# A graph layer on four worker cores: the last columns of the own rows in eighths instead of quarters

## The chip, the cores and the metric

The kernel runs on the 8 cores of one Trainium2 chip. Each core has its own engines (TensorE for matrix products, VectorE, ScalarE, GpSimd, and SyncE, whose queue issues most loads) and its own fast memory; the big matrix lies in device memory. The odd cores are the workers and compute everything. The even cores run a filler (`IDLE_PASSES` copies over their own memory) and touch no data of the result. The metric is the device time of the slowest core in microseconds. The kernel before took 707.41 us, the median of 3 runs (706.68 to 707.58).

## The reference

`x` is 8192 x 256, `adj` 8192 x 8192, `W` 256 x 256, all float32.

```python
h = max(layernorm(x), 0)            # per row, no scale or shift
deg = adj.sum(axis=1)
dis = (deg + 1e-8) ** (-0.5)
a_norm = dis[:, None] * adj * dis[None, :]
out = x + (a_norm @ h) @ W.T + b
```

A worker owns 2048 rows of the result. For them it needs `adj[own, :]` transposed (as the moving operand of the products), every row of `h`, and `dis` of all 8192 rows: `dis` of its own rows on the left and of all rows on the right. A row's degree needs all 8192 entries of that row.

## The kernel before, in words

**Tiles.** Rows come in tiles of 128. A worker has 16 own tiles and 48 others (`OTHERS`), and its 2048 result rows are four quarters of 512 (`QUARTERS`, `BANK`), one accumulator of 512 columns for each quarter and each half of the 256 features (`acc`).

**Rows.** For each other tile n the whole 128 x 8192 block of `adj` is loaded once, in three loads (`THIRDS`) into three slots of `row_sb`, only to be summed: ScalarE sums the first half of each load (L459), VectorE the second (L517); VectorE adds up the parts (`degree`, L522); GpSimd raises it to -0.5 (`power`, L642); ScalarE multiplies tile n of the normalised `x` by it (`scale`, L465). From then on TensorE may use tile n. A load waits until the load three before it has been summed (`load_rows`).

**Chunks.** The transposed own part comes in 128 chunks of two tiles by 512 columns (512 KB). Each goes to one of 35 slots (`AT_SLOTS`) and is used twice: TensorE multiplies it (`products`, L393), and GpSimd adds it to `at_sum` (`add_chunk`, L638, one add for each tile). When all chunks of a quarter have been added, `own_degrees` on VectorE turns the column sums into the degrees of the quarter's own rows: a transpose (L573), a reduction (L577), 16 small copies (L582), a last reduction (L587). GpSimd takes the power (`power_own`, L658), ScalarE scales the four own tiles (`scale_own`, L488). Only then can TensorE use these own tiles.

**The last four other tiles** (`LATE`) are multiplied by `W` at the start, scaled at the end (L469) and added after everything else (`late_products`, L432).

**The end.** After the last product of a quarter ScalarE and VectorE take its accumulators out (`evict`, L482 and L594), TensorE multiplies them by `W` (`times_w`, L416 and L420), then come the late products, then VectorE multiplies by `dis_own` and adds `x` plus bias (L626), and the result is stored. `x` for this (`x_back`, L370) is loaded into chunk slots in the middle of the row loads, at step 38.8, and GpSimd adds the bias to it last of all (L689).

**What sets the order.** Every instruction has a step, a number that counts row tiles: row load q stands at its tile number plus the share loaded (`LOAD_STEP`), a chunk at the number computed from `QUARTER_BEGINS` and `QUARTER_ENDS`, a product at the later of its tile's and its chunk's step (`UNITS`). Each engine's list (`LOAD_ORDER`, `ACT_ORDER`, `DVE_ORDER`, `POOL_ORDER`) is sorted by step once, and each engine runs its list strictly in order. A chunk goes to the slot whose last use in the product order is earliest (`in_slots`), and its load waits for that use (`wait_for_slot`, L311). In the trace one product call of float32 shows as two matrix instructions.

## Time and profile before

| | before |
|---|---|
| time, median of 3 runs | 707.41 us (706.68 to 707.58) |
| profiled execution: its time, its span | 707.89 us, 706.5 us |
| spans of the workers, cores 1, 3, 5, 7 | 705.3, 705.1, 704.1, 706.5 us |
| spans of the even cores | 648.2 to 648.6 us |
| busy share: TensorE, GpSimd, VectorE, ScalarE | 76%, 55%, 51%, 34% |
| device memory read, and mean rate over the span | 279.31 MB, 398 GB/s |
| SyncE queue waiting on ScalarE's row sums | 410.2 us |
| SyncE queue waiting for chunk slots (on TensorE's products) | 105.2 us |

Times of the trace are microseconds from the start of the span. The span runs from the first to the last instruction of a core; the run's time is 1.4 us longer. The page and the answers below are of core 7, the slowest. The shares of busy time are averages over the whole run; which engine is waited for changes along it, so most rows below are pieces of time order.

### The profile page before, as it was taken

The numbers are of one execution on the slowest core, as the hardware profiler recorded it, in microseconds if no ns is written. First come the engines' busy times: TensorE is split into PE (matmuls) and PEld (weight loads), VectorE is DVE, ScalarE is ACT, GpSimd is POOL, SyncE is SP. The second block draws the span as 40 slices with busy tenths as digits, with TensorE's granted clock in tenths as the row PEclk, the third lists the DMA queues.
The fourth block names the chain that finished last, engine by engine and source line by source line (L and its number), as shares of the span: only waits on it lengthen the run. The fifth ranks groups of instructions, "written<-read, shape, count | busy, mean of one in ns | idle before, by whom it ended". The sixth has DMA issues, their size and how long they took to land.

```text
span 706.5 us, 6110 instructions; the slowest of 8 cores (648.2 to 706.5 us)
## 1 busy us (share of the span) xinstructions
PE 533.6 (76%) x1184; PEld 245.0 (35%) x1184; DVE 358.1 (51%) x510; ACT 242.4 (34%) x369; POOL 385.9 (55%) x352
## 2 busy tenths in 40 slices
PE   1858768778657565454569688699859999999997
PEld 0423223223223222222234233244324444444686
DVE  4455455455344453655273744765257545544543
ACT  2334333334223232323242223423234224445540
POOL 3543553552766757697969786466864770100014
PEclk9986877887768888888779989899988999999999
DMA  8999999999999999999999999999999999999973
GB/s 308 421 420 421 421 420 420 420 418 419 416 420 419 419 417 421 416 418 418 417 382 420 417 423 380 402 398 422 416 386 422 407 398 361 418 423 422 400 270 119
DMA packets 45542, 281.83 MB, mean 399 GB/s; under 512 B 5056, under 2 KB 5184, under 8 KB 27200
## 3 DMA queue, kind: packets, MB, share of 16 engines
q1 hardware_dynamic: 42624, 276.19, 95.6%
q10 hardware_dynamic: 2880, 5.24, 2.0%
q8 instruction: 10, 0.16, 0.1%
q14 instruction: 28, 0.23, 0.1%
HBM read 279.31 MB, written 2.10 MB: 398 GB/s over the span
## 4 chain that ended last, share of the span: by engine, by line
DMA 49%; PE 30%; DVE 9%; POOL 7%; issue 4%; ACT 1%; SPq 0%; DVEq 0%; POOLq 0%; ACTq 0%
DMA row_sb<-rows 43%; PE acc L393 24%; DMA at<-turned 6%; POOL at_sum L638 5%; DVE sums L517 5%; PE acc L432 3%; PE acc L420 2%; DVE parts L582 1%; DVE at L626 1%; ACT row_sb L459 1%; POOL dis_own L658 0%; POOL rstd L648 0%; DMA xs<-x_others 0%; PE acc L416 0%; DVE stats L530 0%
## 5 line engine op out<-in xcount | busy, mean ns | idle before, releaser
L393 PE MATMUL acc<-at,xs 128*128 128x512 f32 x704 | 367.6, 683 | 146.1 <-ACT xs L465 146.1
L638 POOL TENSOR_TENSOR at_sum<-at_sum,at 128x512 f32<-128x512 f32 x256 | 323.8, 1265 | 106.5 <-DMA at<-turned 79.9
L517 DVE TENSOR_REDUCE sums<-row_sb 128x1 f32<-128x1408 f32 (+1 forms) x146 | 226.6, 1555 | 300.3 <-DMA row_sb<-rows 300.0
L459 ACT ACTIVATE row_sb<-row_sb 128x1408 f32<-128x1408 f32 (+1 forms) x146 | 193.3, 1324 | 301.0 <-DMA row_sb<-rows 300.9
L393 PEld LDWEIGHTS acc<-at,xs 128*128 128x128 f32 x704 | 152.8, 222 | 358.8 <-issue 358.8
L393 PE MATMUL acc<-at,hd_own 128*128 128x512 f32 x256 | 115.4, 606 | 7.4 <-ACT hd_own L488 5.9
L642 POOL TENSOR_TENSOR dis<-dege,mhalf 128x1 f32<-128x1 f32 x48 | 26.7, 557 | 163.0 <-DVE dege L522 163.0
L393 PEld LDWEIGHTS acc<-at,hd_own 128*128 128x128 f32 x256 | 49.5, 195 | 71.6 <-issue 71.6
L465 ACT ACTIVATE xs<-xs,dis 128x256 f32<-128x256 f32 x44 | 22.4, 508 | 109.9 <-POOL dis L642 109.9
L542 DVE TENSOR_SCALAR xs<-xs,mv,rstd 128x256 f32<-128x256 f32 x48 | 40.8, 856 | 2.9 <-POOL rstd L648 2.9
L648 POOL TENSOR_TENSOR rstd<-vare,mhalf 128x2 f32<-128x2 f32 x24 | 16.9, 704 | 24.0 <-DVE vare L537 24.0
L432 PE MATMUL acc<-hW,at 128*128 128x256 f32 x128 | 27.8, 379 | 0.0
L459 ACT ACTIVATION_READ_ACCUMULATOR row_sb<-row_sb 128x1 f32 x146 | 27.2, 186 | 0.0
L432 PEld LDWEIGHTS acc<-hW,at 128*128 128x128 f32 x128 | 24.3, 190 | 3.3
L530 DVE BATCH_NORM_STATS2 stats<-xs 128x6 f32<-128x256 f32 x48 | 18.1, 418 | 5.8 <-DMA xs<-x_others 5.3
L561 DVE TENSOR_SCALAR hd_own<-hd_own,own_mv,own_rstd 128x256 f32<-128x256 f32 x16 | 16.9, 1089 | 0.1
L582 DVE COPY parts<-folded 32x4 f32<-32x4 f32 x64 | 12.0, 187 | 2.3
L522 DVE TENSOR_REDUCE dege<-sums 128x1 f32<-128x11 f32 x48 | 7.9, 165 | 8.7 <-ACT row_sb L459 4.2
L488 ACT ACTIVATE hd_own<-hd_own,dis_own 128x256 f32<-128x256 f32 x16 | 6.8, 496 | 15.9 <-POOL dis_own L658 15.9
L537 DVE TENSOR_SCALAR vare<-mv 128x2 f32<-128x2 f32 x24 | 9.7, 405 | 4.5 <-DVE mv L533 4.4
L626 DVE SCALAR_TENSOR_TENSOR at<-acc,dis_own,at 128x256 f32<-128x256 f32 x16 | 6.9, 480 | 9.6 <-PE acc L432 9.6
L407 PE MATMUL acc<-wT,hd_own 128*128 128x256 f32 x16 | 6.3, 575 | 5.6 <-ACT hd_own L497 5.6
(37 smaller groups left out, 99.3 us busy)
## 6 DMA issues: line engine op xcount, KB each, us to landing
row_sb<-rows SPq DMA_DIRECT2D x95, 1344.0 KB, 11.9
row_sb<-rows SPq DMA_DIRECT2D x48, 1408.0 KB, 11.3
at<-turned SPq DMA_DIRECT2D x128, 512.0 KB, 12.8
xs<-x_others ACTq DMA_DIRECT2D x20, 256.0 KB, 8.0
hd_own<-x_own SPq DMA_DIRECT2D x4, 512.0 KB, 14.2
at<-x_own SPq DMA_DIRECT2D x4, 512.0 KB, 4.9
out<-at SPq DMA_DIRECT2D x8, 256.0 KB, 2.1
xs<-x_others SPq DMA_DIRECT2D x4, 256.0 KB, 3.8
```

Of the source, the lines that this page charges most:

```text
L393: last = pe.matmul(acc[h][a][:, :], scaled[:, h * T:(h + 1) * T], at[:, s, j, :], start=(k == FIRST_OF_QUARTER[a]), stop=(k == LAST_OF_QUA ...
L432: last = pe.matmul(acc[g][a][:, j * FD:(j + 1) * FD], at[:, s, t % 2, m * T:(m + 1) * T], hW[:, i, :], start=False, stop=(i == LATE - 1 an ...
L459: nc.scalar.activation(row_piece(q), row_piece(q), ACT.Copy, accum_out=row_sum(q)).then_inc(act_summed, 1)
L465: nc.scalar.activation(hd(n), hd(n), ACT.Relu, scale=dis[:, n:n + 1]).then_inc(hd_ready, 1)
L517: nc.vector.tensor_reduce(row_sum(q), row_piece(q), AX_X, ALU.add).then_inc(dve_summed, 1)
L530: nc.vector.bn_stats(stats[:, j, :], xs[:, g % GROUP_SLOTS, j, :]).then_inc(stats_done, 1)
L542: nc.vector.tensor_scalar(hd(n), hd(n), mv[:, i % 2, j, 0:1], rstd[:, i % 2, j:j + 1], ALU.subtract, ALU.mult).then_inc(x_normed, 1)
L561: nc.vector.tensor_scalar(own_hd(m), own_hd(m), own_mv[:, m, 0:1], own_rstd[:, m:m + 1], ALU.subtract, ALU.mult).then_inc(own_normed, 1)
L582: nc.vector.tensor_copy(parts[to * QUADRANT:(to + 1) * QUADRANT, b, :, of], folded[of * QUADRANT:(of + 1) * QUADRANT, :].rearrange("p (m q ...
L638: nc.gpsimd.tensor_tensor(columns, columns, at[:, s, j, :], ALU.add).then_inc(chunk_added, 1)
L642: nc.gpsimd.tensor_tensor(dis[:, n:n + 1], dege[:, n:n + 1], mhalf[:, 0:1], ALU.pow).then_inc(dis_ready, 1)
L648: nc.gpsimd.tensor_tensor(rstd[:, g % 2, :], vare[:, :], mhalf[:, 0:GROUP], ALU.pow).then_inc(rstd_ready, 1)
```

## The change

- **Parts.** The own rows are no longer finished in four quarters but in six parts (`PARTS`): tiles 0 to 3, 4 to 7, then four pairs of tiles, 8-9, 10-11, 12-13, 14-15. Each part has its own `own_degrees`, `power_own` and `scale_own`. Its chunks all lie ahead of a step of its own: the steps at which parts end (`PART_ENDS`) are 12.5, 28.8, 32.9, 34.8, 36.9 and 39.0, where quarters ended at 23.8, 29.2, 34.8 and 38.0.
- **Chunks.** For the later columns of the third and fourth quarters, chunks are four tiles by 256 columns instead of two by 512. There are still 128 chunks of 512 KB, 16 of them of the new shape. GpSimd makes four adds of 256 columns of such a chunk; TensorE makes products of 256 columns.
- **Slots.** 36 slots in `at`, and from the step at which the second quarter's sums have been taken the first half of `at_sum` serves as a 37th. The room comes from `wT` and `dege`, which lose their own tiles (`W` is loaded a second time, at step 44, into `blocks`), and from narrower row slots (`THIRDS`).
- **The end.** `x_back` is loaded behind the last row (`BACK_STEP` 48.5). The last row's last third comes in three loads of 1024, 1024 and 672 columns into chunk slots (`END_SLOT`) instead of row slots. The second half of `times_w`'s operand for the first two quarters goes to a chunk slot too (`AGG_SLOTS` 3).
- **Smaller moves.** `x` tiles of the others are asked for at 2.3 steps ahead instead of 2.8, own `x` tiles of the last two quarters 2.5 ahead of their quarter's first part.

The core of the diff; of each table of steps one line stands, the rest of the moves follow from it.

```diff
-THIRDS = (2816, 2688, 2688)
-THIRD_FIRST = (0, 2816, 5504)
+THIRDS = (2736, 2736, 2720)
+THIRD_FIRST = (0, 2736, 5472)
+END_WIDTHS = (512, 512, 336)
...
-QUARTER_BEGINS = (12.7, 20.2, 31.5, 36.9)
-QUARTER_ENDS = (23.8, 29.2, 34.8, 38.0)
+PARTS = ((0, 4), (4, 4), (8, 2), (10, 2), (12, 2), (14, 2))
+PART_BEGINS = (7.0, 18.3, 31.3, 33.1, 34.5, 37.4)
+PART_ENDS = (12.5, 28.8, 32.9, 34.8, 36.9, 39.0)
...
+for _e, (_first, _count) in enumerate(PARTS):
+    _a = _first // QUARTER_TILES
+    _begin, _end = PART_BEGINS[_e], PART_ENDS[_e]
+    _opens = _first % QUARTER_TILES == 0
+    if _opens:
+        _pairs = [2 * p for p in range(PAIRS) if 2 * p + ON_TIME < _end]
+        CHUNKS += [(n + ON_TIME + 0.2 * _a, "other", n, 2, _first, QUARTER_TILES) for n in _pairs]
+        if _a:
+            load_between(PART_ENDS[_e - 1] + 0.9, _end - 0.1,
+                         [("own", m, 2, QUARTER_TILES * c, QUARTER_TILES)
+                          for m in range(_first - QUARTER_TILES, _first, 2) for c in range(_a, QUARTERS)])
+        _from = 2 * len(_pairs)
+    if _count == QUARTER_TILES:
+        _rest = [("other", n, 2, _first, QUARTER_TILES) for n in range(_from, OTHERS, 2)]
+        _held = [("own", m, 2, _first, QUARTER_TILES) for m in range(_first, OWN_TILES, 2)]
+    else:
+        _rest = []
+        if _opens and (OTHERS - _from) % 4:
+            _rest.append(("other", _from, 2, _first, QUARTER_TILES))
+            _from += 2
+        _fours = range(_from, OTHERS, 4)
+        if not _opens:
+            CHUNKS += [(n + ON_TIME, "other", n, 4, _first, _count) for n in _fours if n + ON_TIME < _end]
+            _fours = [n for n in _fours if n + ON_TIME >= _end]
+        _rest += [("other", n, 4, _first, _count) for n in _fours]
+        _held = [("own", m, 4, _first, _count) for m in range(QUARTER_TILES * _a, OWN_TILES, 4)]
+    load_between(_begin, _end, _rest + _held)
...
+AT_SLOTS = 36
+SUM_SLOT = AT_SLOTS
...
+        elif SUM_SLOT not in held and i >= first_in_sum_slot and last[i] < NEVER:
+            s = SUM_SLOT
+        else:
+            s = min((s for s in held if s != SUM_SLOT or last[i] < NEVER), key=lambda s: last[held[s]])
...
-BACK_STEP = [38.8 + 0.1 * i for i in range(QUARTERS)]
...
+BACK_STEP = [48.5 + 0.1 * i for i in range(QUARTERS)]
+BIAS_STEP = 44.0
+ADD_STEP = [48.5 + 0.1 * i for i in range(QUARTERS)]
...
-    + [(BIAS_STEP, 4, "bias", 0)]
+    + [(BIAS_STEP, 4, "bias", 0), (BIAS_STEP, 4, "w", 0)]
...
-    + [(QUARTER_STEP[b] + POWER_LAG, 4, "power_own", b) for b in range(QUARTERS)])
+    + [(PART_STEP[e] + POWER_LAG, 4, "power_own", e) for e in range(len(PARTS))]
+    + [(ADD_STEP[i], 5, "bias", a) for i, a in enumerate(FINAL_QUARTERS)])
...
+                if q >= END_FROM:
+                    i = (q - END_FROM) // 2
+                    wait_for_slot(sp, END_SLOT[i])
+                    source = rows[n, len(THIRDS) - 1, :, first - THIRD_FIRST[-1]:first - THIRD_FIRST[-1] + 2 * width]
+                    sp.dma_start(slot(END_SLOT[i])[:, 0:2 * width], source).then_inc(end_loaded[i], 16)
+                    return
...
-                for j in range(2):
-                    pool.wait_ge(chunk_added, 2 * c + j)
-                    nc.gpsimd.tensor_tensor(columns, columns, at[:, s, j, :], ALU.add).then_inc(chunk_added, 1)
+                for j in range(tiles):
+                    pool.wait_ge(chunk_added, ADDED[c] + j)
+                    nc.gpsimd.tensor_tensor(columns, columns, chunk_tile(c, j), ALU.add).then_inc(chunk_added, 1)
```

What this does to GpSimd's list, around the powers of other tiles 31 and 32 (`dis`; these two are the first and the last row in each piece). Before:

```order
L642 TENSOR_TENSOR dis<-dege,mhalf 128x1
L638 TENSOR_TENSOR at_sum<-at_sum,at 128x512 x2
L648 TENSOR_TENSOR rstd<-vare,mhalf 128x2
L638 TENSOR_TENSOR at_sum<-at_sum,at 128x512 x6
L642 TENSOR_TENSOR dis<-dege,mhalf 128x1
```

and now:

```order
L754 TENSOR_TENSOR dis<-dis,mhalf 128x1
L744 TENSOR_TENSOR at_sum<-at_sum,at 128x512 x2
L744 TENSOR_TENSOR at_sum<-at_sum,at 128x256 x12
L760 TENSOR_TENSOR rstd<-vare,mhalf 128x2
L744 TENSOR_TENSOR at_sum<-at_sum,at 128x512 x2
L744 TENSOR_TENSOR at_sum<-at_sum 128x256 x4
L754 TENSOR_TENSOR dis<-dis,mhalf 128x1
```

Eight adds of 512 columns have become four of 512 and sixteen of 256; the last four read a chunk that lies in `at_sum`.

TensorE's list in its last stretch of products, from the products before the third quarter's own tiles to the last product (`hd_own` is an own tile, `xs` another's; a call counts once here and twice in the trace). Before:

```order
L393 MATMUL acc<-at,xs 128x512 x16
L393 MATMUL acc<-at,hd_own 128x512 x28
L393 MATMUL acc<-at,xs 128x512 x8
L393 MATMUL acc<-at,hd_own 128x512 x4
L393 MATMUL acc<-at,xs 128x512 x16
L393 MATMUL acc<-at,hd_own 128x512 x32
L393 MATMUL acc<-at,xs 128x512 x48
```

and now, from own tiles 12 and 13 on:

```order
L482 MATMUL acc<-at,hd_own 128x512 x8
L482 MATMUL acc<-at_sum,hd_own 128x256 x4
L482 MATMUL acc<-at,hd_own 128x256 x8
L482 MATMUL acc<-at,xs 128x512 x4
L482 MATMUL acc<-at,xs 128x256 x4
L482 MATMUL acc<-at,xs 128x512 x6
L482 MATMUL acc<-at,xs 128x256 x4
L482 MATMUL acc<-at,xs 128x512 x2
L482 MATMUL acc<-at,hd_own 128x256 x4
L482 MATMUL acc<-at,hd_own 128x512 x8
L482 MATMUL acc<-at_sum,hd_own 128x256 x4
L482 MATMUL acc<-at,hd_own 128x256 x12
```

The blocks of 28 and 32 calls on own tiles are gone: own tiles now come in blocks of 14 to 18 full-width calls' worth between the products of others.

## Rows read from the trace of the kernel before

**Rows 1.** The page: head, GB/s in 40 slices, one kind of load.

```profile
span 706.5 us, 6110 instructions; the slowest of 8 cores (648.2 to 706.5 us)
...
GB/s 308 421 420 421 421 420 420 420 418 419 416 420 419 419 417 421 416 418 418 417 382 420 417 423 380 402 398 422 416 386 422 407 398 361 418 423 422 400 270 119
...
at<-x_own SPq DMA_DIRECT2D x4, 512.0 KB, 4.9
```

**Rows 2.** Stretches: busy us (count) by engine; clock, DMA share, GB/s.

```profile
365.00:375.00 10.00, 10.00 (x25) 4.47 (x24) 6.21 (x7) 4.32 (x8) 9.14 (x8) 1.00 0.95 363
450.00:460.00 10.00, 9.68 (x16) 4.18 (x17) 6.65 (x10) 6.04 (x11) 3.71 (x4) 0.68 0.99 379
582.00:590.00 8.00, 8.00 (x20) 3.52 (x19) 7.43 (x21) 4.09 (x9) 1.01 (x1) 1.00 0.89 321
620.00:640.00 20.00, 20.00 (x48) 8.89 (x47) 9.63 (x8) 9.46 (x14) 1.10 (x2) 1.00 1.00 422
```

**Rows 3.** TensorE in order of time: start, us, instruction, count, [idle before].

```profile
528.98 10.10 PE L393 MATMUL acc<-at,xs 128*128 128x512 f32 x16 [5.70 <-ACT xs L465]
539.43 24.27 PE L393 MATMUL acc<-at,hd_own 128*128 128x512 f32 x56 [0.36 <-ACT hd_own L488]
...
581.41 7.10 PE L393 MATMUL acc<-at,xs 128*128 128x512 f32 x16 [0.54 <-ACT xs L465]
588.35 27.63 PE L393 MATMUL acc<-at,hd_own 128*128 128x512 f32 x64
```

**Rows 4.** The chain that ended last: start, us, engine, line, count.

```profile
657.18 0.32 PE acc L416
...
675.11 21.60 PE acc L432 x100
...
703.33 0.39 DVEq L691
```

**Rows 5.** GpSimd in order of time, columns as in rows 3.

```profile
439.72 5.48 POOL L638 TENSOR_TENSOR at_sum<-at_sum,at 128x512 f32<-128x512 f32 x4
...
494.94 0.62 POOL L642 TENSOR_TENSOR dis<-dege,mhalf 128x1 f32<-128x1 f32 x1 [2.44 <-DVE dege L522]
495.52 16.75 POOL L638 TENSOR_TENSOR at_sum<-at_sum,at 128x512 f32<-128x512 f32 x12
...
574.60 5.49 POOL L638 TENSOR_TENSOR at_sum<-at_sum,at 128x512 f32<-128x512 f32 x4 [1.94 <-DMA at<-turned]
580.05 0.56 POOL L642 TENSOR_TENSOR dis<-dege,mhalf 128x1 f32<-128x1 f32 x1
```

**Rows 6.** VectorE in order of time, columns as in rows 3.

```profile
444.23 3.90 DVE L582 COPY parts<-folded 32x4 f32<-32x4 f32 x16
...
580.26 0.71 DVE L573 STREAM_TRANSPOSE blocks<-at_sum 128x512 f32<-128x512 f32 x1 [2.96 <-POOL at_sum L638]
...
581.93 3.07 DVE L582 COPY parts<-folded 32x4 f32<-32x4 f32 x16
...
644.97 0.17 DVE L522 TENSOR_REDUCE dege<-sums 128x1 f32<-128x11 f32 x1
...
687.09 0.17 DVE L522 TENSOR_REDUCE dege<-sums 128x1 f32<-128x11 f32 x1 [0.23 <-ACT row_sb L459]
```

**Rows 7.** GpSimd by line: count | busy us, mean ns | idle before.

```profile
L638 POOL TENSOR_TENSOR at_sum<-at_sum,at 128x512 f32<-128x512 f32 x256 | 323.8, 1265 | 106.5 <-DMA at<-turned 79.9 <-POOL at_sum L638 0.8
...
L689 POOL TENSOR_TENSOR at<-at,blocks 128x1024 f32<-128x1024 f32 x4 | 9.3, 2350 | 0.0
```

**Rows 8.** ScalarE in order of time, columns as in rows 3.

```profile
586.53 1.71 ACT L488 ACTIVATE hd_own<-hd_own,dis_own 128x256 f32<-128x256 f32 x4 [3.91 <-POOL dis_own L658]
...
645.98 0.51 ACT L465 ACTIVATE xs<-xs,dis 128x256 f32<-128x256 f32 x1 [1.25 <-POOL dis L642]
```

**Rows 9.** The loading queue in order of time, columns as in rows 3.

```profile
574.13 0.33 SPq L370 DMA_DIRECT2D at<-x_own  x1
...
583.50 3.76 SPq L370 DMA_DIRECT2D at<-x_own  x3
```

More of the change, by code:

```diff
@@ L46 @@
     if _n == OTHERS - 1:
-        _widths[4:] = [THIRDS[2] // 4] * 2 + [THIRDS[2] // 8] * 4
+        _widths[4:] = [_w for _w in END_WIDTHS for _ in range(2)]
     LOADS_OF.append(range(len(LOADS), len(LOADS) + len(_widths)))
@@ L82, with load_between @@
-CHUNKS.sort()
-QUARTER_STEP = [max(step for step, _, _, of in CHUNKS if of == a) for a in range(QUARTERS)]
-TURN_LAG, POWER_LAG, SCALE_LAG, PRODUCT_LAG = 0.3, 0.4, 0.5, 0.5
+def load_between(begin, end, chunks):
+    for i, chunk in enumerate(chunks):
+        CHUNKS.append((begin + (end - begin) * (i + 1) / len(chunks), *chunk))
+for _e, (_first, _count) in enumerate(PARTS):
[25 more added lines that the diff above has]
+    load_between(_begin, _end, _rest + _held)
@@ L87, with in_part @@
+CHUNKS.sort()
+ADDED = [0]
+for _chunk in CHUNKS:
+    ADDED.append(ADDED[-1] + _chunk[3])
+def in_part(c, e):
+    _, _, _, _, first, count = CHUNKS[c]
+    return first < PARTS[e][0] + PARTS[e][1] and PARTS[e][0] < first + count
+PART_LAST = [max(c for c in range(len(CHUNKS)) if in_part(c, e)) for e in range(len(PARTS))]
+PART_STEP = [CHUNKS[c][0] for c in PART_LAST]
+TURN_LAG, POWER_LAG, SCALE_LAG, PRODUCT_LAG = 0.3, 0.4, 0.5, 0.4
 UNITS = []
 LATE_CHUNK = {}
-for _c, (_step, _kind, _p, _a) in enumerate(CHUNKS):
-    for _j in range(2):
-        _t = 2 * _p + _j
+for _c, (_step, _kind, _tile, _tiles, _first, _count) in enumerate(CHUNKS):
+    for _j in range(_tiles):
+        _t = _tile + _j
@@ L92 @@
         if _kind == "other" and _t >= LATE_FROM:
-            LATE_CHUNK[_t, _a] = _c
+            for _m in range(_first, _first + _count):
+                LATE_CHUNK[_t, _m] = _c
             continue
-        _known_at = _t + 1 if _kind == "other" else QUARTER_STEP[_t // QUARTER_TILES] + PRODUCT_LAG
+        _known_at = _t + 1 if _kind == "other" else PART_STEP[part_of(_t)] + PRODUCT_LAG
         UNITS.append((max(_known_at, _step + 0.1), _c, _j))
@@ L123, in in_slots @@
     return out
-AT_SLOTS = 35
-AGG_SLOTS = 2
-NEVER = len(UNITS)
-_slots = in_slots([LAST_OF_CHUNK.get(c, NEVER) for c in range(len(CHUNKS))] + [NEVER] * (AGG_SLOTS + QUARTERS), AT_SLOTS)
+_slots = in_slots([LAST_OF_CHUNK.get(c, NEVER) for c in range(len(CHUNKS))] + [NEVER] * (AGG_SLOTS + QUARTERS + len(END_WIDTHS)),
+                  sum(step < PART_STEP[HALF_PARTS - 1] + 0.6 for step, *_ in CHUNKS))
 AT_SLOT = _slots[:len(CHUNKS)]
 AGG_SLOT = _slots[len(CHUNKS):len(CHUNKS) + AGG_SLOTS]
-BACK_SLOT = _slots[len(CHUNKS) + AGG_SLOTS:]
+BACK_SLOT = _slots[len(CHUNKS) + AGG_SLOTS:len(CHUNKS) + AGG_SLOTS + QUARTERS]
+END_SLOT = _slots[len(CHUNKS) + AGG_SLOTS + QUARTERS:]
 GROUP = 2
@@ L365, in _ @@
                 elif what == "bias":
-                    sp.wait_ge(quadrants_folded, QUARTERS)
+                    sp.wait_ge(products_done, max(LAST_OF_TILE["other", n] for n in X_TILES[GROUPS - GROUP_SLOTS]) + 1)
                     sp.dma_start(b_sb, bias).then_inc(b_loaded, 16)
+                elif what == "w":
+                    sp.wait_ge(quadrants_folded, len(PARTS))
+                    sp.dma_start(wT, w_turned).then_inc(w_loaded, 16)
                 else:
@@ L721 @@
         turned_own = adj[own].T
-        others = np.concatenate([turned_own[own0 + OWN:], turned_own[:own0]]).reshape(PAIRS, 2, T, QUARTERS, BANK)
-        mine = turned_own[own].reshape(OWN_PAIRS, 2, T, QUARTERS, BANK)
-        turned = np.stack([(others if kind == "other" else mine)[p, :, :, a].transpose(1, 0, 2)
-                           for _, kind, p, a in CHUNKS])
+        of_kind = {"other": np.concatenate([turned_own[own0 + OWN:], turned_own[:own0]]), "own": turned_own[own]}
+        turned = np.stack([
+            of_kind[kind][tile * T:(tile + tiles) * T, first * T:(first + count) * T].reshape(tiles, T, count * T)
+            .transpose(1, 0, 2).reshape(T, tiles * count * T) for _, kind, tile, tiles, first, count in CHUNKS])
         by_row = np.concatenate([adj[own0 + OWN:], adj[:own0]]).reshape(OTHERS, T, N)
```

212 lines of the change are left out of this document (120 added, 92 removed).

## The prediction

> **What bounds the kernel now.** I read the page first. It shows two things that nearly fill the run. The loads move about 420 GB/s from the second slice to the 38th, with dips to 380, 361 and the like between slices 20 and 34 [rows 1]; and TensorE is busy to the end. The average (TensorE 76%) does not say which of the two the end waits for, so the chain of waits comes next: its last part is TensorE alone, the products with `W` from 657.18, the late products, a short tail to 703.33 [rows 4]. Then TensorE in order of time, to see when it last waited for anything: 5.70 us before 528.98, 0.36 us before 539.43, 0.54 us before 581.41, nothing after that [rows 3]. So from 539.43 on the end is TensorE's remaining work. That work can be checked against the program's order: 272 matrix instructions of products stand from the first own tile of the third quarter on; an instruction takes 0.43 us there (64 in 27.63 us, granted clock 1.00 [rows 2, 3]); 272 x 0.43 = 117.0, plus 0.5 of waiting gives 657.0, and the trace has 657.18 [rows 4].
>
> Against this stands the row side. Tile 43, the last whose products belong in this stretch, was scaled at 645.98 + 0.51 = 646.5 [rows 8]. Its 16 instructions need 6.9 us, so with no backlog products would end at 653.4. The backlog is 657.2 - 653.4 = 3.8 us. Its origin is the order: 64 instructions on the own tiles of the fourth quarter stand in one block at 588.35, behind a degree that exists only from 586.53 [rows 3, 8]. So both sides must move for the end to move by more than 3.8 us.
>
> **The change part by part.**
>
> *`x` for the result behind the last row.* Four loads of 0.52 MB leave the row stretch ahead of tile 43: 2.10 MB at 422 GB/s [rows 2] are 5.0 us. They also waited for chunk slots with row loads queued behind them: the first went at 574.13, the other three only from 583.50 [rows 9], and in 582 to 590 the rate was 321 instead of 422 [rows 2], 8 x 101/422 = 1.9 us. Together 6.9 us earlier for tile 43.
>
> *Six parts instead of four quarters.* Each costs VectorE a wait for the last adds, a transpose, a reduction and 16 copies. Alone the copies take 3.07 us; the whole from the transpose at 580.26 to the first scaled tile is 6.3 us [rows 6, 8]. In that time VectorE sums no row and the row slots fill up. The price in transfer shows after the first two quarters: 363 GB/s over 10 us (1.4 us lost) and 379 over 10 us (1.0) [rows 2]. Two more at 1.2 each: 2.4 us later. Transpose and reduction halve in width, so less is possible; nothing is the lower end, and the upper is the 1.9 us dip of 582 to 590 for each, 3.8. I keep 2.4. Tile 43 is then scaled at 646.5 - 6.9 + 2.4 = 642.0, and its products end at 648.9 at the earliest.
>
> The small copies are where a rule could speak against the change. At the second quarter they started while an add of GpSimd was running (439.72, 5.48 us long) and took 3.90 us [rows 5, 6], 0.8 more than at 581.93, where the adds had ended. The Trainium skill, "SBUF — State Buffer" (section "Who interferes with whom"), says that a VectorE copy in a two-port mode and a GpSimd instruction lock each other out for a whole instruction. The trace agrees so far as these 0.8 us show. By the rule alone each copy could wait for an add, 16 x 1.27 = 20 us for a part; nothing near that is in the rows. In my sum the 0.8 us counts for the rival below.
>
> *Parts of two tiles: what is late next on TensorE.* By the order, 176 instructions' worth (a call of 256 columns counts half) stand from the first product of own tiles 12 and 13 on, 75.7 us. When are these tiles ready? The last chunk they need stands 230.3 MB into the loads; the last chunk of the fourth quarter before stood at 234.9 MB. 4.6 MB are 10.9 us. That chunk's adds began at 574.60 [rows 5], so here at 563.7; two adds of 1.41 us (the spacing in the run of twelve, (16.75 - 1.27)/11 [rows 5, 7]) give 566.5, and 6.3 us for the degrees 572.8. 572.8 + 75.7 = 648.5. Own tiles 14 and 15 stand at 239.1 MB, 4.2 MB later than the old last chunk but with the 2.1 MB of `x` and its stall no longer between later rows; ready near 596.5, with 112 instructions left (48.2 us): 644.7, no bound. So the row side (648.9) and the own tiles (648.5) come out together, and the old blocks of 28 and 32 calls no longer stand in a row.
>
> *TensorE further back.* From the first product of other tile 32 on, 320 instructions' worth are left, 137.6 us. Before, the power of tile 32 began at 494.94 with 2.44 us of idle time ahead of it [rows 5]. Now 1.0 MB more stands ahead of it (2.4 us), and GpSimd has more to do between the powers of tiles 31 and 32, which needs the next price.
>
> *Adds of 256 columns.* The trace has none. Below it is half of 1265 ns, above it the whole. Between 512 columns (1265) and 1024 (2350) [rows 7] the slope is 2.12 ns a column, which puts 256 columns at 722 ns; with the 0.14 us between two adds 0.87 us. I take that, since two rows on one line carry it, though the 1024 row reads a repeated operand. Four adds of 512 and sixteen of 256 with one power of the variance are then 4 x 1.41 + 16 x 0.87 + 0.9 = 20.4 us, and the 7.5 MB loaded in that step take 17.8 us: a lag of 2.6 us. Tile 32 is ready near 496.5 + 2.4 + 2.6 = 501.5. After a stop TensorE is slower for a while: 16 instructions took 10.10 us at 528.98 instead of 6.9 [rows 3], and a stretch with a stop has a granted clock of 0.68 [rows 2]. So 501.5 + 137.6 + 3.2 = 642.3. That is below 648.5 and leaves room for about 6 us of short waits. In all, the 64 narrow adds cost GpSimd 64 x 0.87 - 32 x 1.41 = 10.6 us more, hidden behind loads except for this lag.
>
> *Narrow products.* 256 columns take 0.217 us in the late products (100 in 21.60 us [rows 4]), half of 0.43, so TensorE's total stays.
>
> *The other edits.* 37 slots instead of 35 and the earlier first part take away waits for slots; while the loads run at 420 GB/s such a wait costs nothing, and the gain is within the dips that I leave as they were. The second load of `W`, 0.26 MB, is 0.6 us for rows 44 to 47 only. The three last loads no longer wait for row slots. Row 47's degree stood at 687.09 [rows 6]; 6.9 and about 1.5 earlier, 2.4 and 0.6 later, is 681.7, and its late products are asked for only after three quarters of them, near 689. That cover is 6 us wide.
>
> *`x` at the end, the wait that is added.* The loads land behind the last row: row 47 near 681, four times 1.24 us more. Single loads took 4.9 us [rows 1], so the first is there by 683.5 and the last by about 687. GpSimd then adds the bias four times 2.35 us [rows 7], 683.5 to 692.9. VectorE needs the last of them near 695. The cover is 2 us; beyond that each microsecond counts in full.
>
> **Sum.** Products end at 648.9 at the earliest; I add half of the 3.2 us of one more such slow start between parts and take 650.5. That is 657.2 - 650.5 = 6.7 us earlier. What follows is unchanged in length (46.1 us to 703.33 [rows 4], and the rest of the span). The profiled execution took 707.89 us, 0.48 above the median of the runs: 707.89 - 6.7 - 0.48 = 700.7 us.
>
> **Rivals.**
>
> *A. A larger gain.* The two more degree passes stall nothing, no slow start falls in the last stretch, and own tiles 12 and 13 come 2 us earlier with the rest: tile 43 is scaled at 639.6, products end at 646.5, 10.7 us earlier than 657.2, 696.7. For it: half-width transposes. Against: each quarter left a dip.
>
> *B. A smaller gain, VectorE.* The copies are slowed at every part by 0.8 us or wait longer for adds, and rows lose 3.8 instead of 2.4 us and another microsecond at each of the last parts: 703.5.
>
> *C. A smaller gain, the end.* `x` lands 5 us later than reckoned (in the middle of the rows its like took that long because of the queue): GpSimd ends at 697.9, 3 us beyond need, 703.7.
>
> *D. Slower: GpSimd.* If an add of 256 columns costs as much as one of 512, 1.41 with its gap, the sixteen adds before tile 32 cost 8.6 us more, and its power comes near 508.6. From there to the power of tile 38 stand 14 wide adds, 44 narrow ones and 10.5 us of powers: 58 x 1.41 + 10.5 = 92.3, so 600.9. With 132 instructions left (56.8 us) and 1.2 us to scale, products end at 658.9, and VectorE, waiting for parts, holds up rows besides: 1.7 us slower at least, near 711. It decides from about 1.2 us an add. Against it: the line through two rows.
>
> *E. No change.* The backlog only moves: a part between 8 and 13 comes as late as the third quarter did (539.43), with as much behind it. 707.
>
> **How the numbers follow.** Forecast (699 to 703) 0.55, A 0.13, B 0.10, C 0.08, D 0.08, E 0.06. Less than 0.2% (1.4 us) can't be told from no change. Faster: forecast, A, B, C = 0.86; same: E = 0.06; slower: D = 0.08. The forecast's own range is 699 to 703. From 696.5 to 706 the range takes in A, B and C and leaves out D and E and a little below.
>
> **What would show it.** Right: tile 43 scaled near 642; products end near 650.5, with TensorE's last waits short and in front of own tiles 12, 13 or an other tile; a 256-column add near 0.72 us; no dip like that of 582 to 590; GpSimd's last bias add over before VectorE's last quarter. Wrong: a narrow add above 1.1 us, the power of tile 38 later than before, VectorE waiting for the bias at the end, or loads well under 420 GB/s after a part.

## The result, and the profile after

The changed kernel takes 699.56 us, the median of 4 runs (699.12 to 700.15), the kernel before in the same comparison 707.25 us (706.68 to 707.58): a ratio of 0.9893, 95% interval 0.9875 to 0.991. Between the two profiled executions the span falls from 706.5 to 697.7 us. The slowest worker is core 5, with spans of 696.5, 696.5, 697.7 and 696.8 us on the four workers; the rows of the changed kernel are of core 5.

The page of the changed kernel: head, GB/s by slice, the chain by engine, the loads of `x` at the end.

```profile
span 697.7 us, 6474 instructions; the slowest of 8 cores (666.4 to 697.7 us)
...
GB/s 311 423 419 424 421 417 418 422 418 419 416 422 328 415 423 423 419 420 421 419 424 421 419 419 421 367 411 418 420 420 418 400 418 390 351 426 425 427 414 166
...
DMA 57%; POOL 15%; DVE 12%; PE 7%; issue 6%; SPq 1%; ACT 0%; POOLq 0%; DVEq 0%; ACTq 0%
...
at<-x_own SPq DMA_DIRECT2D x4, 512.0 KB, 12.1
```

The many small dips of the second half of [rows 1] have become four deep ones: 328, 367, 390 and 351 GB/s. TensorE in order of time (start, us, instruction, count, [idle before]), which answers to [rows 3]:

```profile
502.90 9.52 PE L482 MATMUL acc<-at,xs 128*128 128x512 f32 x16 [6.54 <-ACT xs L563]
513.97 8.83 PE L482 MATMUL acc<-at,hd_own 128*128 128x512 f32 x24 [1.54 <-ACT hd_own L587]
...
538.01 10.56 PE L482 MATMUL acc<-at,hd_own 128*128 128x512 f32 x32 [0.84 <-ACT hd_own L587]
...
571.66 7.11 PE L482 MATMUL acc<-at,hd_own 128*128 128x512 f32 x16 [0.76 <-ACT hd_own L587]
...
613.03 27.70 PE L482 MATMUL acc<-at,xs 128*128 128x512 f32 x92
641.33 7.12 PE L482 MATMUL acc<-at,xs 128*128 128x512 f32 x24 [0.59 <-ACT xs L563]
648.38 0.38 PE L506 MATMUL acc<-zeros 1*128 1x512 bf16 x1
```

Where TensorE never waited after 581.41 before, it now waits 0.59 us for tile 43 and has nothing left but that tile's products. The two sides lie so close that the profile of a second run of the same kernel shows no wait behind own tiles 12 and 13 at 572.14, and its products end at 648.26. Here and below, products end where TensorE's next instruction starts: 648.38 now, 657.11 before (the chain of waits, as in [rows 4], has 648.45 and 657.18). They end 8.7 us earlier, and this is the whole gain in span: from there to the end of the span it is 49.3 and 49.4 us (697.7 - 648.38, 706.5 - 657.11). The medians differ by less, 7.7 us: the profiled execution before took 707.89 us, 0.64 above the median of 707.25, the one after 699.12 us, 0.44 below its own.

GpSimd in order of time, which answers to [rows 5]: the powers of tiles 32 and 43 (`dis`), then the power of row 47 and the bias adds.

```profile
498.27 3.32 POOL L744 TENSOR_TENSOR at_sum<-at_sum 128x256 f32<-128x256 f32 x4
501.55 0.55 POOL L754 TENSOR_TENSOR dis<-dis,mhalf 128x1 f32<-128x1 f32 x1
...
639.98 0.55 POOL L754 TENSOR_TENSOR dis<-dis,mhalf 128x1 f32<-128x1 f32 x1 [9.58 <-DVE dis L624]
...
680.02 0.55 POOL L754 TENSOR_TENSOR dis<-dis,mhalf 128x1 f32<-128x1 f32 x1 [8.56 <-DVE dis L624]
680.54 9.28 POOL L750 TENSOR_TENSOR at<-at,xs 128x1024 f32<-128x1024 f32 x4
```

GpSimd by form (count | busy us, mean ns | idle before), which answers to [rows 7]:

```profile
L744 POOL TENSOR_TENSOR at_sum<-at_sum,at 128x512 f32<-128x512 f32 x222 | 281.3, 1267 | 90.1 <-DMA at<-turned 66.6 <-POOL at_sum L744 1.1
L744 POOL TENSOR_TENSOR at_sum<-at_sum,at 128x256 f32<-128x256 f32 x60 | 43.6, 726 | 10.3 <-DMA at<-turned 2.7
```

Stretches of the changed kernel (busy us (count) by engine; clock, DMA share, GB/s), the first, second, fourth, fifth and last place where the degrees of a part are taken (below: a degree pass), and one where rows alone are loaded; they answer to [rows 2]:

```profile
215.00:225.00 10.00, 7.05 (x13) 3.22 (x14) 7.64 (x12) 4.95 (x10) 6.61 (x6) 0.70 0.72 259
440.00:450.00 10.00, 10.00 (x21) 4.37 (x20) 9.46 (x21) 4.82 (x10) 4.22 (x4) 0.85 0.87 335
...
540.00:550.00 10.00, 10.00 (x32) 5.89 (x31) 7.09 (x10) 3.38 (x5) 6.82 (x8) 1.00 0.96 380
565.00:575.00 10.00, 9.24 (x26) 4.67 (x25) 7.08 (x23) 3.67 (x6) 4.38 (x7) 1.00 1.01 407
590.00:600.00 10.00, 10.00 (x32) 5.89 (x31) 7.29 (x19) 4.34 (x9) 1.25 (x2) 1.00 0.79 302
620.00:640.00 20.00, 20.00 (x71) 13.10 (x70) 9.78 (x8) 9.63 (x14) 1.13 (x3) 1.00 1.02 426
```

Against about 421 GB/s the first, second and last pass lose 3.8, 2.0 and 2.8 us of transfer, roughly two to three times what I had read from [rows 2]; the fourth and fifth lose 1.0 and 0.3, and around the third, 505 to 515, the rate is 415. Two engines' rows show what stands still in a pass. ScalarE in order of time, at the first part and at the last, and at tile 43 ([rows 8] before):

```profile
217.30 1.71 ACT L587 ACTIVATE hd_own<-hd_own,dis_own 128x256 f32<-128x256 f32 x4 [8.34 <-POOL dis_own L771]
...
593.32 0.51 ACT L587 ACTIVATE hd_own<-hd_own,dis_own 128x256 f32<-128x256 f32 x1 [3.04 <-POOL dis_own L771]
...
640.67 0.51 ACT L563 ACTIVATE xs<-xs,dis 128x256 f32<-128x256 f32 x1 [1.26 <-POOL dis L754]
```

VectorE's small copies at the first, third and last part ([rows 6] before):

```profile
211.68 4.08 DVE L685 COPY parts<-folded 32x4 f32<-32x4 f32 x16
...
506.06 5.97 DVE L685 COPY parts<-folded 32x2 f32<-32x2 f32 x16
...
589.09 3.03 DVE L685 COPY parts<-folded 32x2 f32<-32x2 f32 x16
```

Not only VectorE stops summing rows during a degree pass. ScalarE too stands in its list at the scaling of the own tiles and waits for the power, 8.34 and 3.04 us here. Both row engines stand still together, the row slots fill, and the loading queue stops.

The copies took 4.08 us where GpSimd was still adding (two adds, 210.54 to 213.21) and 3.03 us with GpSimd idle; their width makes no difference, as copies of four columns take 3.07 us alone ([rows 6]). The Trainium skill, "SBUF — State Buffer" (section "Who interferes with whom"), has a VectorE instruction in a two-port mode and a GpSimd instruction lock each other out for a whole instruction. The trace agrees: all of the 1 us lies in a single copy, which stood beside an add of 1.26 us that had begun at 211.95:

```profile
212.06 1.17 DVE L685 COPY parts<-folded 32x4 f32<-32x4 f32 x1
```

The other fifteen took 0.16 to 0.17 us. One add in progress holds up one copy, not sixteen; in the pass at 506.06, where adds ran through most of it, five adds each held up one copy (1.15 us once and 0.64 to 0.65 four times), and the sixteen took 5.97 us.

The waits of the loading queue on engines (us in total, times, longest):

```profile
SPq L422 <- ACT row_sb L557: 462.4, 134, 8.2
SPq L422 <- DVE sums L619: 41.1, 17, 8.6
...
SPq L388 <- PE acc L482: 12.0, 7, 4.9
```

Its wait for chunk slots, 105.2 us before, is down to 12.0. The longest waits of its row loads, 8.2 and 8.6 us, are for the sums of the two row engines.

### The profile page after: what moved, and what is told of

The parts are those of the page before. It is cut to its first block, busy times and chain, and to the rows that moved or that the text cites. A ratio compares the mean times of both kernels' runs of the same rounds, so it can differ in the third digit from the quotient of the medians.

```text
span 697.7 us, 6474 instructions; the slowest of 8 cores (666.4 to 697.7 us)
## 1 busy us (share of the span) xinstructions
PE 522.9 (75%) x1280; PEld 259.0 (37%) x1280; DVE 361.2 (52%) x548; ACT 241.8 (35%) x369; POOL 392.2 (56%) x386
## 4 chain that ended last, share of the span: by engine, by line
DMA 57%; POOL 15%; DVE 12%; PE 7%; issue 6%; SPq 1%; ACT 0%; POOLq 0%; DVEq 0%; ACTq 0%
DMA row_sb<-rows 45%; POOL at_sum L744 15%; DMA at<-turned 11%; DVE sums L619 8%; PE acc L525 3%; PE acc L512 2%; DVE parts L685 2%; PE acc L482 2%; DVE at L732 1%; DMA xs<-x_others 0%; POOL rstd L760 0%; PE acc L506 0%; DVE blocks L675 0%; DVE folded L679 0%; DVE xs L644 0%
## 5 line engine op out<-in xcount | busy, mean ns | idle before, releaser
L482 PE MATMUL acc<-at,xs 128*128 128x512 f32 (+1 forms) x752 | 357.9, 636 | 146.9 <-ACT xs L563 146.9
L744 POOL TENSOR_TENSOR at_sum<-at_sum,at 128x512 f32<-128x512 f32 (+1 forms) x282 | 324.8, 1152 | 100.4 <-DMA at<-turned 69.4
L619 DVE TENSOR_REDUCE sums<-row_sb 128x1 f32<-128x1368 f32 x143 | 224.7, 1574 | 288.0 <-DMA row_sb<-rows 288.0
L557 ACT ACTIVATE row_sb<-row_sb 128x1368 f32<-128x1368 f32 x143 | 191.6, 1340 | 265.0 <-DMA row_sb<-rows 264.6
L482 PE MATMUL acc<-at,hd_own 128*128 128x512 f32 (+1 forms) x280 | 107.9, 538 | 9.3 <-ACT hd_own L587 9.3
L754 POOL TENSOR_TENSOR dis<-dis,mhalf 128x1 f32<-128x1 f32 x48 | 26.5, 553 | 111.0 <-DVE dis L624 111.0
L685 DVE COPY parts<-folded 32x2 f32<-32x2 f32 (+1 forms) x96 | 21.7, 226 | 3.4
L512 PE MATMUL acc<-blocks,at 128*128 128x256 f32 x48 | 13.2, 396 | 0.0
L663 DVE TENSOR_SCALAR hd_own<-hd_own,own_mv,own_rstd 128x256 f32<-128x256 f32 x16 | 11.0, 733 | 0.7 <-POOL own_rstd L764 0.7
L624 DVE TENSOR_REDUCE dis<-sums 128x1 f32<-128x11 f32 x48 | 7.9, 165 | 5.8 <-DVE sums L619 0.9
## 6 DMA issues: line engine op xcount, KB each, us to landing
at<-x_own SPq DMA_DIRECT2D x4, 512.0 KB, 12.1
```

The lines of the kernel that those rows point to most:

```text
L482: last = pe.matmul(acc[h][a][:, at_column:at_column + T * CHUNKS[c][5]], scaled[:, h * T:(h + 1) * T], chunk_tile(c, j), start=(k == FIRST ...
L512: pe.matmul(acc[g][a][:, j * FD:(j + 1) * FD], agg(h, a)[:, m * T:(m + 1) * T], wT[:, h, :], start=False, stop=False)
L557: nc.scalar.activation(row_piece(q), row_piece(q), ACT.Copy, accum_out=row_sum(q)).then_inc(act_summed, 1)
L619: nc.vector.tensor_reduce(row_sum(q), row_piece(q), AX_X, ALU.add).then_inc(dve_summed, 1)
L685: nc.vector.tensor_copy(parts[to * QUADRANT:(to + 1) * QUADRANT, first:first + count, of], folded[of * QUADRANT:(of + 1) * QUADRANT, 0:QUA ...
L744: nc.gpsimd.tensor_tensor(columns, columns, chunk_tile(c, j), ALU.add).then_inc(chunk_added, 1)
```

## The experiments

Each was compared with the kernel before on its own chip; ratios are to that kernel, with 95% intervals. The kernel before had medians of 707.25 to 708.09 us in these comparisons, so the ratios are the safer figures where two rows lie close.

| kernel | median us | ratio | products end (slowest core) | power of tile 43 |
|---|---|---|---|---|
| before | 707.25 | 1 | 657.11 | 645.28 |
| changed | 699.56 | 0.9893 (0.9875 to 0.991) | 648.38 | 639.98 |
| changed, `x` in the middle | 702.63 | 0.9938 (0.9914 to 0.9961) | 651.57 | 641.72 |
| before, `x` at the end | 707.76 | 0.9999 (0.9987 to 1.001) | 656.86 | 642.29 |
| changed, four parts | 717.49 | 1.0144 (1.0128 to 1.0161) | 664.57 | 645.27 |
| ScalarE helps | 698.71 | 0.9871 (0.9847 to 0.9896) | 648.57 | 640.16 |
| the same, scaled later | 698.17 | 0.9862 (0.9844 to 0.9879) | 647.83 | 635.32 |
| dear narrow adds | 708.92 | 1.0024 (1.0006 to 1.0042) | 657.72 | 649.31 |
| 35 slots | 704.40 | 0.9967 (0.9945 to 0.999) | 653.24 | 644.68 |
| first part late | 697.71 | 0.9854 (0.9835 to 0.9873) | 646.87 | 638.47 |
| both | 698.13 | 0.9856 (0.984 to 0.9873) | 647.42 | 635.10 |
| both, one scaling earlier | 698.57 | 0.9871 (0.9852 to 0.9891) | 647.32 | 635.60 |

The changed kernel again, beside "both", and the one with the first part late again, beside the last:

> The changed kernel as it is, timed beside the one above on the same chip: 699.6 within 0.7, ratio to before 0.989.

699.06 us, ratio 0.9874 (0.9858 to 0.989).

> The kernel with the first part late alone, beside the one above on the same chip: ratio to before 0.9854 as in its first run, 697.7; products end near 646.9.

697.88 us, ratio 0.9863 (0.9843 to 0.9883). So one kernel's ratio moves by 0.001 to 0.002 between two comparisons, and smaller differences than that are not read below.

**`x` back in the middle.**

```diff
-BACK_STEP = [48.5 + 0.1 * i for i in range(QUARTERS)]
+BACK_STEP = [39.3 + 0.1 * i for i in range(QUARTERS)]
```

> The changed kernel, with only x for the result loaded among the row loads again (steps 39.3 to 39.6). Theory R (the end now hangs on the row loads: TensorE waits for tile 43 and everything after it is fixed work): 2.10 MB at 422 GB/s go ahead of tile 43, 5.0 us, and up to 2 us more if the loads wait for slots, so 704.6 to 706.5, TensorE's products end near 653.5. Rival T (the end hangs on TensorE's backlog and the own tiles, as before the change): 699.6 as it was, products end at 648.4.

702.63 us. TensorE's last products, and a stretch (columns as above):

```profile
643.07 8.57 PE L482 MATMUL acc<-at,xs 128*128 128x512 f32 x24 [2.74 <-ACT xs L563]
651.57 0.38 PE L506 MATMUL acc<-zeros 1*128 1x512 bf16 x1
...
590.00:600.00 10.00, 10.00 (x32) 5.91 (x32) 5.60 (x10) 3.36 (x5) 0.70 (x1) 1.00 1.01 418
```

Tile 43's power is 1.7 us later, and after the longer wait its 24 instructions take 8.57 instead of 7.12 us: 3.2 us together, the whole difference in where products end. The 1.45 us are this core's: on the other three workers they took 7.12 or 7.13 us after waits of 2.33 to 2.74, and the products end at 649.56 to 650.62. Tile 43's delay is 1.7 and not 5 to 7 because the same ten microseconds, 590 to 600, now carry 418 GB/s instead of 302: a load of `x` needs no row slot, so it runs while no row is summed. Moved to the end, `x` leaves that hole empty, 10 x 116/421 = 2.8 us of it.

**`x` at the end, in the kernel before.**

```diff
-BACK_STEP = [38.8 + 0.1 * i for i in range(QUARTERS)]
+BACK_STEP = [48.5 + 0.1 * i for i in range(QUARTERS)]
```

> The kernel before, with only x for the result loaded behind the last row (step 48.5). Theory R and parts together: rows come about 7 us earlier, but the last quarter's four own tiles are ready no earlier (last chunk 234.9 MB into the loads, ready at 586.5, 160 instructions left, 68.8 us), so products end at 655.3 at best: 1.9 us faster at most, 705.3 to 707.4. Rival X (the whole gain is the moved x): 699.6 to 700.5.

707.76 us where 705.3 to 707.4 was expected: no change. The stretch of the dip and the end of the products:

```profile
582.00:590.00 8.00, 8.00 (x20) 3.60 (x19) 7.35 (x20) 4.08 (x9) 1.01 (x1) 1.00 0.39 130
```

```profile
656.86 0.39 PE L416 MATMUL acc<-zeros 1*128 1x512 bf16 x1
```

The dip of [rows 2] does not go with the `x` loads, it deepens from 321 to 130 GB/s: the degree pass made it. Tile 43 comes 3.0 us earlier, and nothing follows, as TensorE's backlog sets the end: it waits for nothing after 539.69.

**The change with four parts.** `PARTS` are tiles 0-3, 4-7, 8-11, 12-15; everything else as changed.

```diff
-PART_ENDS = (12.5, 28.8, 32.9, 34.8, 36.9, 39.0)
+PART_ENDS = (12.5, 28.8, 34.8, 38.0)
```

> The changed kernel with four parts again: tiles 8-11 and 12-15 in one part each, ending at 34.8 and 38.0, all chunks two tiles by 512 columns; x at the end, the slots, the early first part and the last loads stay. Theory R and parts together: own tiles 12 to 15 again stand in one block behind 234.9 MB, products end near 655 instead of 648.4, so 705 to 707. Rival X (x and slots make the gain, the parts nothing): 698 to 700, since two degree passes are saved.

717.49 us, slower than before, further than any theory had it. TensorE:

```profile
583.74 8.80 PE L482 MATMUL acc<-at,xs 128*128 128x512 f32 x16 [4.21 <-ACT xs L563]
...
664.57 0.38 PE L506 MATMUL acc<-zeros 1*128 1x512 bf16 x1
```

TensorE stands still for 3.4 us before 541.53 and 4.2 before 583.74, while 48 and then 72 instructions' worth of own products are still locked up: the earlier `x` tiles and slots are of no use without something that TensorE may multiply. Against the kernel before, the products end 7.5 us later: the last wait ends 2.3 us later (583.74 against 581.41), 184 instructions stand from there instead of 176 (3.4 us), and the first 16 take 8.80 instead of 7.10 us. So without the two further parts nothing is left of the gain. This does not price them alone, since the steps of the other moves were laid out for six parts.

**ScalarE helps in the hole.** Six half loads just behind the degree passes are summed by ScalarE instead of VectorE.

```diff
-        _engine = ("act", "dve")[_i % 2]
+        _engine = "act" if any(0 <= _at - t < HELP_FOR for t in HELP_FROM) else ("act", "dve")[_i % 2]
```

> The changed kernel, with the six half loads that VectorE would sum directly behind its six degree passes summed by ScalarE instead. Theory R, with the dips in the transfer rate (slices at 328, 367, 390 and 351 GB/s, together about 11 us) laid to VectorE, which sums no row during a degree pass: the dips shrink, tile 43 comes 4 to 7 us earlier, until TensorE's own work bounds (products end near 643 to 645): 694.5 to 697. Rival L (the dips are the loads' own or GpSimd's): 699.6, dips as they were. Rival S: ScalarE becomes late itself with two sums a load (3.05 us of 3.25 a load): 700 to 702.

698.71 us and products end at 648.57, where 694.5 to 697 was expected: a miss. ScalarE was itself held up behind its wait for the power, 22.3 us in six waits, and could not take the work. So the same with the scaling put later in its list:

```diff
-TURN_LAG, POWER_LAG, SCALE_LAG, PRODUCT_LAG = 0.3, 0.4, 0.5, 0.4
+TURN_LAG, POWER_LAG, SCALE_LAG, PRODUCT_LAG = 0.3, 0.4, 0.8, 0.5
```

> As the kernel in which ScalarE sums six half loads for VectorE, and besides ScalarE's scaling of own tiles stands at 0.8 steps behind a part's last chunk instead of 0.5, own products at 0.5 instead of 0.4. Theory W (during a degree pass ScalarE too sums no row, because its list stands at the scaling of own tiles and waits for the pass: 27.8 us in six waits in the changed kernel): the dips of the transfer rate shrink (slices at 328 and 351 GB/s to 390 or more), tile 43's power comes at 637 to 638 instead of 640.0; TensorE's own work then bounds, since own tiles 12 and 13 come no earlier: 698 to 699.6. Rival L (the dips are not the sums'): dips as they were, 698.7 to 701.

698.17 us. ScalarE's waits for the power of own tiles are down to 1.0 us in 2. At the first part the stop has only moved: ScalarE waits 7.63 us at the scaling of a row tile, whose degree VectorE takes behind the pass, and 215 to 225 still has 310 GB/s. The dip of 351 GB/s around the last part is 400. ScalarE at the first part, GpSimd's power of tile 43, and TensorE:

```profile
218.86 0.51 ACT L567 ACTIVATE xs<-xs,dis 128x256 f32<-128x256 f32 x1 [7.63 <-POOL dis L758]
```

```profile
635.32 0.55 POOL L758 TENSOR_TENSOR dis<-dis,mhalf 128x1 f32<-128x1 f32 x1 [10.35 <-DVE dis L628]
```

```profile
537.59 12.26 PE L486 MATMUL acc<-at,hd_own 128*128 128x512 f32 x32 [2.52 <-ACT hd_own L591]
...
647.83 0.39 PE L510 MATMUL acc<-zeros 1*128 1x512 bf16 x1
```

Tile 43 is 4.7 us earlier than in the changed kernel and the end moves by 0.6: TensorE's own work, without a wait from 537.59 on, is the bound here. That both row engines stood still in a degree pass, and that the two edits together give the row side 4.7 us back, is shown. The later scalings alone were not run, so how much is ScalarE's wait and how much VectorE's is open; and the time shows no gain from it beyond what two comparisons of one kernel differ by.

**Dear narrow adds.** Each add of 256 columns is made as two of 128, so that one costs 1.19 us with its gaps (2 x (0.455 + 0.14)).

> The changed kernel, with each add of 256 columns made as two adds of 128, so that the 64 narrow adds cost 2 x (0.45 + 0.14) = 1.19 us each instead of 0.87 (estimate from 0.18 us and 2.12 ns a column), 20 us of GpSimd's time more in all. It is rival D of the prediction at the price from which it was said to decide. Theory D: row powers 32 to 38 queue behind the adds, tile 38's power comes 6 to 14 us later than 587.7, products end 3 to 10 us later: 703 to 710. Rival H (GpSimd's adds are hidden behind the loads): 699.6 to 700.5.

708.92 us. GpSimd by form, and TensorE:

```profile
L754 POOL TENSOR_TENSOR at_sum<-at_sum,at 128x128 f32<-128x128 f32 x60 | 27.4, 456 | 8.6
```

```profile
509.39 8.55 PE L483 MATMUL acc<-at,xs 128*128 128x512 f32 x16 [11.66 <-ACT xs L564]
...
657.72 0.38 PE L507 MATMUL acc<-zeros 1*128 1x512 bf16 x1
```

At 1.19 us an add the whole gain is gone, and it goes where rival D had it: the power of tile 32 comes at 508.04 instead of 501.55, that of tile 38 at 596.92 instead of 587.74, and the products end 9.3 us later. Theory D had each of these in its range. Rival D had put the turning point at about 1.2 us an add and its end of products, 658.9, at 1.41; here 657.72 is reached at 1.19 already. So adds begin to decide below 1.2 us; from what price on, no run shows.

**35 chunk slots.**

```diff
-AT_SLOTS = 36
+AT_SLOTS = 34
```

> The changed kernel with 34 chunk slots and the one in the column sums, 35 in all as before the change. Theory S (waits for slots made the row side late before: the queue waited 105 us for slots before and 12 us now, and the moved x explains only 1.7 to 3.0 of the 5.3 us by which tile 43 is earlier): waits come back, tile 43 2 to 3.6 us later, 701 to 703. Rival N (with the new order of parts 35 slots do, the loads keep their rate through a wait): 699.6 to 700.3.

704.40 us. The queue's wait for chunk slots, and TensorE:

```profile
SPq L388 <- PE acc L482: 73.1, 30, 12.6
```

```profile
577.34 10.56 PE L482 MATMUL acc<-at,hd_own 128*128 128x512 f32 x32 [0.97 <-ACT hd_own L587]
...
653.24 0.38 PE L506 MATMUL acc<-zeros 1*128 1x512 bf16 x1
```

Two slots fewer (34 and the one in `at_sum`) cost 4.8 us, more than the 1.4 to 3.4 that were expected. TensorE's last wait is again for own tiles 12 and 13, which come 5.7 us later than in the changed kernel (577.34 against 571.66), and tile 43's power is 4.7 us later. The slots are the largest single item that I had put down as nothing. Whether two more slots would have helped the kernel before was not run.

**The first part late.**

```diff
-PART_BEGINS = (7.0, 18.3, 31.3, 33.1, 34.5, 37.4)
-PART_ENDS = (12.5, 28.8, 32.9, 34.8, 36.9, 39.0)
+PART_BEGINS = (12.7, 20.2, 31.3, 33.1, 34.5, 37.4)
+PART_ENDS = (23.8, 28.8, 32.9, 34.8, 36.9, 39.0)
```

> The changed kernel with the first part's chunks spread as before (it ends at step 23.8 instead of 12.5, the second begins at 20.2). Theory S: own tiles 0 to 3 come 11 steps later, their chunks hold slots longer, the queue waits for slots again, and TensorE has more to do after step 24; 701 to 704. Rival N (the early first part brings nothing, its degree pass only moves a dip of 3.9 us): 698.5 to 700.

697.71 us, the lowest median of all and below both theories, and 697.88 when timed again; the changed kernel had 699.56 and 699.06, so by the medians it is better by 1.2 to 1.9 us. The two were never timed on one chip, and by the ratios it is 0.8 to 2.8 us, not far above what the comparisons tell apart. The traces agree with each other: products end at 646.87 and 646.50, in the changed kernel at 648.38 and 648.26. TensorE:

```profile
639.82 7.12 PE L482 MATMUL acc<-at,xs 128*128 128x512 f32 x24 [0.41 <-ACT xs L563]
646.87 0.39 PE L506 MATMUL acc<-zeros 1*128 1x512 bf16 x1
```

Taken at step 12.5 the first part costs the loads 3.8 us in a stretch (215 to 225) where rows are the bound, and brings nothing; at 23.8 a dip of 351 GB/s remains, but later, and everything behind it comes 1.5 us earlier.

**Both:** the first part late, and ScalarE helping with its scalings later.

> After with the first part's end behind load 23.8 (as in e8) and with six half loads summed by ScalarE and its scalings put later (as in e5). Theory A (the two gains add, as one acts on the early transfers and the other on the late ones): e8 gained 1.9 us and e5 1.4 us against after, so some 696.3, between 695.5 and 697; the products end near 645.7. Rival B (TensorE's own work is by then the bound, as e5's last wait at 537 us shows): no more than the better of the two, 697.4 to 698.2, products end 646.9 or later, and TensorE waits for nothing behind 575 us. The last degree pass's slice is above 380 GB/s by both.

698.13 us (697.48 to 698.3), 0.9 below the changed kernel on the same chip (698.86 to 699.56): rival B, no sum of gains. Tile 43's power is at 635.10, 4.9 us earlier than in the changed kernel, and waits for TensorE, which ends at 647.42 without a wait since 537.18. At 537.18 it had waited 2.77 us; in the changed kernel, with the shorter lag, 0.84.

**One scaling earlier.** This was to take that wait away.

```diff
-    + [(PART_STEP[e] + SCALE_LAG, 2, "scale_own", e) for e in range(len(PARTS))]
+    + [(PART_STEP[e] + (0.5 if e == 2 else SCALE_LAG), 2, "scale_own", e) for e in range(len(PARTS))]
```

> As the run with both edits, but the own tiles 8 and 9 are scaled one row sum earlier (lag 0.5, as in the changed kernel); the other parts keep 0.8. There their power was ready at 534.5, ScalarE had first a row sum to wait for and scaled at 536.54, and TensorE waited 2.77 us before 537.18 and never again. Theory B (TensorE's work from there is the bound): it starts near 535.3, its 110.2 us of work end near 645.4, perhaps 1 us earlier as the stop is shorter; time 696 to 697; tile 43's power stays near 635. Rival R (that wait was not what the end rested on, or the row sum put behind the scaling costs the loads as much): products end at 647 or later, 698.

698.57 us, and the edit missed its place: the part scaled before 537 is that of tiles 10 and 11, not 8 and 9, and the wait is 2.77 us as before. Whether an earlier scaling there would pay stays open. But the four workers of this run show something else. TensorE and the stretch 537 to 550, on core 1 and then on core 3:

```profile
537.08 12.26 PE L486 MATMUL acc<-at,hd_own 128*128 128x512 f32 x32 [2.77 <-ACT hd_own L591]
...
647.32 0.38 PE L510 MATMUL acc<-zeros 1*128 1x512 bf16 x1
```

```profile
537.00:550.00 13.00, 12.92 (x34) 7.14 (x35) 6.93 (x10) 4.25 (x7) 9.06 (x12) 0.87 1.01 417
```

```profile
537.13 10.56 PE L486 MATMUL acc<-at,hd_own 128*128 128x512 f32 x32 [2.74 <-ACT hd_own L591]
...
645.67 0.39 PE L510 MATMUL acc<-zeros 1*128 1x512 bf16 x1
```

```profile
537.00:550.00 13.00, 12.87 (x38) 7.33 (x39) 6.90 (x10) 4.24 (x7) 9.05 (x12) 1.00 1.01 418
```

The waits are alike, and the block of 32 takes 12.26 us on one core and 10.56 on the other, at a granted clock of 0.87 and 1.00, so that for a part of it one core was at 1.2 GHz and the other at 2.4 throughout. The 1.70 us stay to the end (647.32 against 645.67), as TensorE waits for nothing more. Over the three kernels with the later scalings and so with this wait (2.48 to 2.91 us), 8 of 12 workers had the slow block (12.06 to 12.26 us); in both profiles of the changed kernel, both with the first part late and the one where ScalarE only helps, with a wait of 0.76 to 0.86 us, none of 20. What decides between the cores is not shown. The time is that of the slowest worker, and at 8 in 12 all four are rarely spared. This is a part of why the later scalings did not bring what tile 43 gained.

## Why the prediction was right, and where it was not

The median is 699.56 us where 700.7 was forecast (own range 699 to 703), and the mechanism is that of the forecast: row side and own tiles come out together, at the changed kernel's 641.33 and 571.66. That the row side came out where it was forecast is luck: three of its terms were wrong by several microseconds and made up for one another. Of the signs named beforehand, one for being wrong did appear, loads well under 420 GB/s after a part (259, 335 and 302 in the stretches above), and one for being right did not, as a dip like that of 582 to 590 is still there at 590 to 600. The others came as named: TensorE's waits from 531 on are under 1 us, tile 38's power is earlier (587.74 against 591.33), and VectorE did not wait for the bias. The median lies 1.1 us below the forecast, the end of products 2.1: the forecast took off the 0.48 us by which the profiled execution before was above its median, and the one after was 0.44 below.

- **The bound before.** Confirmed by the `x` move alone: tile 43 was 3.0 us earlier and the time did not move. The backlog had been put at 3.8 us, and 3.0 is still inside it.
- **Own tiles 12 and 13.** Scaled by 571.9 (571.01 and 0.91 us), forecast 572.8; from 571.66 to the end of the products 76.7 us, forecast 75.7.
- **Tile 32.** Power at 501.55 and scaled by 502.8, forecast 501.5. The 16 instructions after the stop took 9.52 us, 2.6 more than 6.9; 3.2 had been allowed.
- **Narrow adds.** 726 ns, forecast 722 from the line through 512 and 1024 columns. The dear adds show rival D's path; at the 1.2 us from which it was said to decide, the whole gain is gone already.
- **Tile 43.** Power at 639.98 and scaled by 641.2, forecast 642.0. The sum is near, but these terms were not:
  - *`x` moved: 6.9 us.* Measured 1.7 (undone in the changed kernel) and 3.0 (done alone). The failed step is the reading of 582 to 590: I took its 321 GB/s as the queue standing behind `x`. It was a degree pass, and the `x` loads were what still flowed in it.
  - *A degree pass: 1.2 us each.* The stretches show 3.8, 2.0 and 2.8 for the first, second and last, and 1.0 or less for the three between; one price for every pass was wrong. I counted VectorE's pass and left out ScalarE, whose list stops at the scaling; the ScalarE row of [rows 8], with 3.91 us of waiting for `dis_own`, said so.
  - *Slots: nothing.* "While the loads run at 420 GB/s such a wait costs nothing" failed: with two slots fewer the products end 4.9 us later and tile 43's power is 4.7 us later. A load that waits for a slot holds up the row loads behind it in the same queue (73.1 us of such waits instead of 12.0), and with 35 slots a dip at slice 30 of that kernel's page is back (351 GB/s), like the 386 of [rows 1]. The first part's early end, also counted as nothing, costs 1.5 us at tile 43's power and at the end of products.
- **TensorE's end.** One more slow start between parts was allowed for, 1.6 us; none fell there (7.12 us for the last 24). That and the 0.5 us by which the products ended ahead of 648.9 make up the 2.1 us between 650.5 and 648.38.
- **The end.** `x` took 12.1 us to land, as it was issued at 669.25 among the last row loads, not the 4.9 of [rows 1]; but row 47's power began at 680.02 (forecast 681.7 for its scaling), and the bias adds ran from 680.54 to 689.82 without a gap, forecast 692.9. No add waited for its load. Rival C did not come: GpSimd ended 3.1 us earlier than reckoned.
- **Rival B.** What it names did happen: the copies took 5.97, 4.36, 4.08 and 4.06 us in four passes and 3.03 in two. It did not reach the end: around the two slowest, at 506 and 532, the loads kept 415 GB/s (505 to 515) and 422 (530 to 540), with 380 only behind the second. The 20 us a part that I had drawn from the rule of the Trainium skill ("SBUF — State Buffer", "Who interferes with whom") were a misreading: a copy waits for the one add that is running, so the adds in progress bound the loss, and not the sixteen copies.
- **Rival A** had 646.5 for the end of products; the kernel with the first part late reaches 646.87, by taking away a degree pass's cost and not by the half-width transposes.

What is not settled: the single undoings (3.2, 4.9, 16.2 us for four parts, -1.5) do not add to the 8.7 us; that each moves the bound to the other side is the likely reason. So the gain cannot be split over the edits. Not undone one by one were the row slots and `W`, the three last loads and the smaller moves, and no edit but the `x` move was tried in the kernel before.
